# Four turns of a gated cross-attention stack: pairs of jobs joined at barriers, or two free lanes joined by a table of counts

### What does this kernel compute?

```
for a in 0..3:
    x = x + tanh(g_xattn[a]) * attention_a(layernorm(x), context)
    x = x + tanh(g_ffn[a])   * ffn_a(layernorm(x))
attention_0: 16 heads of 8, relu on q, k, v, softmax
attention_1: 16 heads of 8, adjacency bias and a mask per sequence, output projection
attention_2: 16 heads of 8, one shared mask, output projection
attention_3: one head of 64 with q, k, v from one weight, tiled 16 times, projected
ffn_0: a selu gate network and 8 selu experts 128->512->128, the best 2 weighted
ffn_1: two linear layers with activations rounded to 8 bits and ternary weights, gelu between
ffn_2: 8 silu experts with low-rank additions, hidden width 256, the best 2 weighted
ffn_3: tokens cut into 8 heads of 16, 16 gelu experts, the best 2 weighted, projected
```

### What was edited?

All four turns are in flight: `x`, its transpose and the context's transpose have one buffer per turn. The jobs are ordered by layer and then by turn (A0 of turns 0 to 3, then A1 of turns 0 to 3, ...). Each engine has two lanes, one with all attention jobs and one with all feed-forward jobs, with no barrier between jobs other than their own semaphores. The programs are cut by a bare `yield` before every wait, and `play` takes the pieces of the two lanes in the order that a table of counts gives for the engine (`a108` is 108 pieces of the attention lane); what is left of a lane at the end is then issued. On PE the table ends with `f693`, and on ACT with `f470`.

Smaller parts: `x` is loaded straight into its own buffer without a copy; the query projection of A2 is done in A2 and no longer at the end of F1; the grouped order of slots is used in A2 alone; turns 0 and 1 (before: 0 and 2) add their own query bias on VectorE in A1; the masks are loaded in other places; some buffers share memory (`cr` with `b1q`, `gate3` and `qp3` with the weight ring of F0).

```diff
-def steps(turns):
-    order = []
-    for p in range(turns // 2):
-        i, j = 2 * p, 2 * p + 1
-        order.append(((i, 0), (i - 1, 3) if p else None))
-        for n in range(4):
-            order.append(((j, n), (i, n)))
-            if n < 3:
-                order.append(((i, n + 1), (j, n)))
-    return order + [(None, (turns - 1, 3))]
...
+def jobs_of(turns):
+    return [(i, a) for a in range(4) for i in range(turns)]
+def lane(jobs, part):
+    for job in jobs:
+        yield from part(*job)
+def play(order, **lanes):
+    for g in lanes.values():
+        next(g)
+    for name, count in runs(order):
+        for _ in range(count):
+            next(lanes[name], None)
+    for g in lanes.values():
+        for _ in g:
+            pass
+def runs(order):
+    return [(word[0], int(word[1:] or 1)) for word in order.split()]
+OWN_BIAS = (0, 1)
...
+ORDER = {
+    "PE": (
+        "a108 f6 a5 f4 a3 f5 a f16 a6 f3 a4 f4 a19 f2 a2 f2 a5 f3 a4 f4 a4 f2 a7 f2 a6 f3 a4 f4 a5 f2 a3 f2 a6 f3 "
...
+        "f10 a f2 a f5 a f5 a2 f2 a4 f6 a f10 a f2 a f7 a f2 a2 f2 a4 f4 a f4 a f12 a f a f11 a2 f693 "
+    ),
...
-        x = [sb(f"x{s}", [P, NT, D]) for s in range(2)]
+        x = [sb(f"x{i}", [P, NT, D]) for i in range(turns)]
+        xT = [sb(f"xT{i}", [P, T]) for i in range(turns)]
+        cT = [sb(f"cT{i}", [P, T]) for i in range(turns)]
...
         def attention_over(eng, job):
-            last = before(job, 0)
+            last = before(job)
             if last is not None:
-                eng.wait_ge(*of("x_done", last[0], 8, 2 * last[1] + 1))
+                eng.wait_ge(*of("x_done", last[0], 2 * last[1] + 1))
...
-            for at, ff in order:
-                play((attention(*at) if at[1] < 3 else class_attention(at[0])) if at else None,
-                     layers[ff[1]](ff[0]) if ff else None)
+            play(ORDER["PE"], a=lane(jobs, lambda i, a: attention(i, a) if a < 3 else class_attention(i)),
+                 f=lane(jobs, lambda i, n: layers[n](i)))
```

More of the change, by code:

```diff
@@ L49, with slots_of @@
 LN_OF_FFN = (1, 3, 5, 7)
-def steps(turns):
-    order = []
-    for p in range(turns // 2):
-        i, j = 2 * p, 2 * p + 1
-        order.append(((i, 0), (i - 1, 3) if p else None))
-        for n in range(4):
-            order.append(((j, n), (i, n)))
-            if n < 3:
-                order.append(((i, n + 1), (j, n)))
-    return order + [(None, (turns - 1, 3))]
[L65 to L91, removed]
+def jobs_of(turns):
[15 more added lines that the diff above has]
+OWN_BIAS = (0, 1)
+def slots_of(a):
+    grouped = a == 2
     out = [("max", n) for n in range(NK + 2)] + [("shift", 0)]
@@ L101, in slots_of @@
     out += [("back", 0)] + [("exp", n) for n in range(NK + 4, 2 * NK)] + [("back", 1)]
[L102 to L105, removed]
+    return out
 def n_T(n):
@@ L129 @@
 }
+ORDER = {
[14 rows of a table added]
+    ),
+    "ACT": (
[8 rows of a table added]
+    ),
+    "DVE": (
[12 rows of a table added]
+    ),
+    "POOL": (
+        "a33 f a10 f a11 f a24 f3 a2 f a4 f a7 f3 a3 f a6 f4 a13 f a9 f a3 f a6 f5 a2 f292 "
+    ),
+    "SP": (
+        "a50 f4 "
+    ),
+}
 def flamingo(nc, A, out, turns=TURNS):
@@ L134, in flamingo @@
     ALU, ACT, AX = mybir.AluOpType, mybir.ActivationFunctionType, mybir.AxisListType
-    order = steps(turns)
+    jobs = jobs_of(turns)
     ctx = ExitStack()
@@ L163, in flamingo @@
         mhalf = sb("mhalf", [P, NT])
-        x = [sb(f"x{s}", [P, NT, D]) for s in range(2)]
+        x = [sb(f"x{i}", [P, NT, D]) for i in range(turns)]
+        xT = [sb(f"xT{i}", [P, T]) for i in range(turns)]
+        cT = [sb(f"cT{i}", [P, T]) for i in range(turns)]
+        normed = [xT[i][:].rearrange("p (t d) -> p t d", t=NT) for i in range(turns)]
         xn = [sb(f"xn{s}", [P, NT, D]) for s in range(2)]
-        xT = [sb(f"xT{s}", [P, T]) for s in range(2)]
-        cT = [sb(f"cT{s}", [P, T]) for s in range(2)]
         stats = [sb(f"stats{s}", [P, NT, 6]) for s in range(2)]
@@ L269, in place, with of @@
         def place(i, a):
-            return 6 * (i // 2) + 2 * a + i % 2
+            return turns * a + i
         def upto(name, m, n):
             return sem(name), PER_ATTENTION[name] * m + n
-        def of(name, i, per, n):
-            return sem(f"{name}_{i % 2}"), per * (i // 2) + n
+        def of(name, i, n):
+            return sem(f"{name}_{i}"), n
         def projected(i, a):
-            return 4 * (i // 2) + 2 * (a - 1) + i % 2 + 1
+            return turns * (a - 1) + i + 1
         def slot_read(m, slot):
@@ L288, in slot_read, with before @@
             return upto({"max": "max_ready", "shift": "nmT", "exp": "p_ready", "back": "att_part"}[kind], m, n + 1)
[L290 to L296, removed]
+        def before(job):
             n = jobs.index(job)
@@ L306, in attention_over @@
         def attention_over(eng, job):
-            last = before(job, 0)
+            last = before(job)
             if last is not None:
-                eng.wait_ge(*of("x_done", last[0], 8, 2 * last[1] + 1))
+                eng.wait_ge(*of("x_done", last[0], 2 * last[1] + 1))
         def experts_over(eng, job):
-            last = before(job, 1)
+            last = before(job)
             if last is not None:
-                eng.wait_ge(*of("x_done", last[0], 8, 2 * last[1] + 2))
+                eng.wait_ge(*of("x_done", last[0], 2 * last[1] + 2))
         def expert_in(eng, k):
@@ L363, in _, with query_mask_in @@
             mk = A["mask1_k"].rearrange("(n p) k -> p n k", p=P)
[L365 to L375, removed]
+            def query_mask_in(i):
+                if i:
+                    pool.wait_ge(*upto("max_ready", place(i - 1, 1), 2 * NK))
+                pool.dma_start(m1[:], mq[:, i * NT:(i + 1) * NT, :]).then_inc(sem("query_mask"), 16)
@@ L376, in bias, with key_mask_in @@
+            def key_mask_in(i):
+                if i:
+                    pool.wait_ge(sem("biased"), 2 * NK * i)
+                pool.dma_start(bfull_in, mk[:, i * NT:(i + 1) * NT, :]).then_inc(sem("key_mask"), 16)
+            def bias(to, source, adj):
+                step(pool.tensor_scalar(to[:], source[:], 0.0, NEG, ALU.is_equal, ALU.mult))
                 for b in range(NB):
-                    step(pool.tensor_tensor(to[:, 2 * b:2 * b + 2, :], to[:, 2 * b:2 * b + 2, :],
-                                            (W["adj_q"], W["adj_k"])[side][:], ALU.add))
@@ L379, in bias @@
-                pool.engine_nop().then_inc(sem(("m1f_ready", "bfull_ready")[side]), 1)
+                    step(pool.tensor_tensor(to[:, 2 * b:2 * b + 2, :], to[:, 2 * b:2 * b + 2, :], adj[:], ALU.add))
             def query_bias(i):
[L383 to L387, removed]
@@ L388, in query_bias @@
-                pool.engine_nop().then_inc(sem("b1q_ready"), 1)
+                pool.wait_ge(sem("query_mask"), 16 * (i + 1))
+                bias(m1f, m1, W["adj_q"])
+                pool.engine_nop().then_inc(sem("m1f_ready"), 1)
+                if i not in OWN_BIAS:
+                    step(pool.tensor_copy(b1q[:, 0], m1f[:]))
+                    step(pool.tensor_tensor(m1f[:], m1f[:], b1q[:, 0], ALU.subtract))
+                    step(pool.tensor_copy(b1q[:, 1], m1f[:]))
+                    pool.engine_nop().then_inc(sem("b1q_ready"), 1)
@@ L438, in attention @@
[L438 to L443, removed]
+                    yield
+                    yield from key_parts(0)
+                    yield from key_stack(0)
+                if place(i, a) == 1:
+                    yield
+                    query_mask_in(0)
+                    yield
+                    key_mask_in(0)
@@ L444, in attention @@
+                if after is not None:
+                    yield
+                    yield from key_parts(place(*after))
+                if place(i, a) == 1:
+                    yield
+                    query_bias(0)
+                    yield
+                    key_bias(0)
+                if a == 1 and i + 1 < turns:
+                    yield
+                    query_mask_in(i + 1)
+                    yield
                     query_bias(i + 1)
-                    mask_in(i + 1, 1)
@@ L446, in attention @@
                 if after is not None:
[L447 to L450, removed]
+                    yield
+                    yield from key_stack(place(*after))
+                if a == 1 and i + 1 < turns:
+                    yield
+                    key_mask_in(i + 1)
+                yield
+                root(0)
+                if a == 1 and i + 1 < turns:
+                    yield
+                    key_bias(i + 1)
@@ L461, in experts @@
                 if n == 1:
-                    for at in BIT_ROOTS:
-                        yield at
-                        root(i)
+                    for _ in range(2):
+                        yield
+                        root(1)
                 if n < 3:
-                    yield OVER[n] + 1.0
```

(159 more changed lines are left out.)

543 lines of the change are left out of this document (293 added, 250 removed), and 31 rows, old and new, of the table ORDER.

### What does the profiler show before the change?

One profiled execution on the slowest core, in us unless ns is written; L12 is line 12 of the kernel. 1 busy time (PEld: TensorE's weight loads), 2 busy tenths in 40 slices (PEclk: granted clock), 3 DMA queues, 4 the chain that ended last, 5 costly groups with the idle time before them and its releaser, 6 DMA issues.

```text
span 1863.5 us, 21139 instructions
## 1 busy us (share of the span) xinstructions
PE 1343.2 (72%) x7708; PEld 662.2 (36%) x7708; DVE 994.2 (53%) x2496; ACT 756.8 (41%) x1106; POOL 389.9 (21%) x456
## 2 busy tenths in 40 slices
PE   3458978765767897858576797876565789785756
PEld 2324545441223444521212455444122344452111
DVE  2446548657774534452643663765676453445342
ACT  0035634521414162246367563453142416224635
POOL 4424010222111000024324401021202100001524
PEclk9878988887659897968679998898675989796959
DMA  8203122121022100012422312210102110002221
GB/s 259 67 18 66 43 53 53 55 52 18 9 26 24 13 1 1 1 43 80 65 63 52 68 47 51 52 58 18 17 4 32 22 15 2 1 1 46 68 67 58
DMA packets 49223, 78.57 MB, mean 42 GB/s; under 512 B 15056, under 2 KB 34273, under 8 KB 48497
## 3 DMA queue, kind: packets, MB, share of 16 engines
q0 software_dynamic: 18752, 34.69, 8.3%
q1 hardware_dynamic: 25616, 25.25, 6.9%
q10 hardware_dynamic: 4752, 17.30, 3.2%
HBM read 52.63 MB, written 2.10 MB: 29 GB/s over the span
## 4 chain that ended last, share of the span: by engine, by line
PE 49%; DVE 23%; ACT 9%; issue 8%; DMA 5%; POOL 3%; SPq 2%; ACTq 0%; POOLq 0%; DVEq 0%
PE ps L776 7%; DVE nm L1324 5%; PE ps L641 4%; PE ps L792 4%; PE ps L887 4%; PE ps L943 3%; PE ps L877 3%; PE ps L889 3%; PE ps L932 3%; PE ps L590 2%; PE ps L595 2%; ACT hT L1177 2%; DVE xn L1254 2%; DVE acc L1465 2%; PE ps L622 2%
## 5 line engine op out<-in xcount | busy, mean ns | idle before, releaser
L1324 DVE TENSOR_REDUCE nm<-ps 128x4 f32<-128x1024 f32 x160 | 192.1, 1222 | 84.6 <-PE ps L595 83.9
L1177 ACT ACTIVATE hT<-ps,w_l_b 128x512 f32<-128x512 f32 x256 | 158.8, 684 | 105.2 <-PE ps L932 102.8
L776 PEld LDWEIGHTS ps<-l_ring,hT 128*128 128x128 f32 x1152 | 160.1, 212 | 101.0 <-issue 100.5
L776 PE MATMUL ps<-l_ring,hT 128*128 128x128 f32 x1152 | 165.2, 298 | 41.2 <-DVE acc L1465 34.1
L360 POOL TENSOR_TENSOR rstd<-vare,mhalf 128x4 f32<-128x4 f32 x40 | 40.7, 1019 | 692.1 <-DVE vare L1247 607.8
L1535 DVE SCALAR_TENSOR_TENSOR hT<-ex,rl 128x512 f32<-128x512 f32 x144 | 111.5, 785 | 132.9 <-ACT rl L1107 117.1
L792 PE MATMUL ps<-xT,l_ring 128*128 128x512 f32 x288 | 169.6, 680 | 17.7 <-DMA l_ring<-in_l_wio 9.6
L932 PE MATMUL ps<-ex,w1s 96*128 96x512 bf16 x256 | 105.1, 453 | 63.9 <-ACT hT L1177 44.2
L1055 ACT ACTIVATE pT<-ps 128x1024 f32<-128x1024 f32 x128 | 128.4, 1027 | 47.5 <-PE ps L622 46.3
L641 PE MATMUL ps<-pT,vA 128*32 128x256 f32 x1536 | 117.9, 432 | 39.9 <-ACT oT L1033 32.1
L408 POOL DMA_DIRECT2D kS<-kp x144 | 80.9, 570 | 309.4 <-PE ps L622 309.1
(11 more groups left out here) (269 smaller groups left out, 2168.2 us busy)
## 6 DMA issues: line engine op xcount, KB each, us to landing
l_ring<-in_l_wio ACTq DMA_DIRECT2D x33, 512.0 KB, 3.6
gate<-f_gate_rows POOLq DMA_DIRECT2D x64, 256.0 KB, 3.6
kS<-kp POOLq DMA_DIRECT2D x144, 64.0 KB, 4.0
qS<-qp SPq DMA_DIRECT2D x144, 64.0 KB
w_l_w<-in_l_w SPq DMA_DIRECT2D x3, 1024.0 KB
ex<-gate POOLq DMA_DIRECT2D x24, 128.0 KB, 4.5
pT<-in_l_wo SPq DMA_DIRECT2D x1, 2048.0 KB
m<-in_mask_k POOLq DMA_DIRECT2D x4, 512.0 KB, 5.0
```

Of the source, the lines that this page charges most:

```text
L776: last = pe.matmul(bank(7)[:, t * P:(t + 1) * P], hT[:, e % 2, fc, t * P:(t + 1) * P], wo[:, fc * P:(fc + 1) * P], start=fc == 0, stop=fc ...
L1177: act.activation(hid3[:, n % 8, :], bank(5 + n % 2), ACT.Gelu, bias=W["l3_b1"][:, ep:ep + 1])\
L1324: ins = dve.tensor_reduce(nm[:, 2 * b:2 * b + 2, :, j].rearrange("p t g -> p g t"), ps[:, sl:sl + 2, :].rearrange("p g (t k) -> p g t k", ...
```

### How fast was the old version?

| | before |
|---|---|
| median of 3 runs | 1866.73 us (1859.57 to 1870.88) |
| span of the profiled execution | 1863.5 us |
| TensorE (PE) busy | 1343.2 us (72%) |
| VectorE (DVE) busy | 994.2 us (53%) |
| ScalarE (ACT) busy | 756.8 us (41%) |
| GpSimd (POOL) busy | 389.9 us (21%) |
| chain that ended last | PE 49%, DVE 23%, ACT 9%, issue 8%, DMA 5% |

### Did it help?

Run time went down by 6.7%.

| | before | after |
|---|---|---|
| median | 1866.15 us (1859.57 to 1870.88, 4 runs) | 1737.53 us (1733.06 to 1742.30, 4 runs) |
| ratio to before | | 0.933 (95% interval 0.9291 to 0.9369) |
| span of the profiled execution | 1863.5 us | 1735.5 us |

The account below looks back on a forecast made before the run. The prediction took the step, as long as its slower job, to bound the kernel. 1867 us less 138 of feed-forward idle time plus 30 for attention moved from F3 gave about 1759; it forecast 1757 us, range 1680 to 1840.

Parts of the forecast that it names:

- What bounds the kernel before is the step: Whole kernel: each step holds one attention and one feed-forward job and lasts as long as the slower one.
- The change takes up to 138 us of idle time away: Feed-forward lane after F1 jobs: idle 40.6 and 28.3 us per pair of turns, about 138 us in all, removable.
- The dropped copy of `x` and the moved query projection of A2: Loading of x and A2's later query projection: a few us either way.
- attention to catch up beside F0 and F2: With four turns in flight, F1 can follow F1 while attention catches up beside F0 and F2.
- An F3 costs about 88 us: End of PE's table: nearly all four F3 now run alone; such a job took about 88 us, PE busy 54.9.
- moving attention away from F3 costs 25 to 40 us: A0 and A3 work from beside F3 moves earlier and competes for PE: 25 to 40 us lost.
- PE has room: PE beside F1: busy 45.0 of 77 us; its 1343 us of work stay, 28% of the span free.
- The rival: fixed counts that misjudge durations cost 4 us in each job: Engine queues: one lane's wait holds the other; 32 jobs lose 128 us, ending near 1890 us; slower by over 1%: 0.09.

### Why was the prediction right, and where terms of it were wrong?

The main cause of the 128 us between the profiled executions is that the feed-forward lane no longer waits for attention beside the F1 jobs: 105.5 us of its idle time are gone. The forecast was 1757 us in a range of 1680 to 1840, from a sum of 1867 - 138 + 30 that gives 1759; measured were 1737.5 us.

**What bounds the kernel before is the step, as long as its slower job.** Right. The lane of feed-forward jobs was idle for 136.9 us before, all of it after F1 jobs of 52 to 70 us that stood beside an A1 or A2 of 80 to 111 us. With attention jobs and feed-forward jobs put back into step, and everything else of the change kept, the kernel took 1890.2 us, against 1739.7 for the base of all these runs, the changed kernel with its table written anew in the same order. The idle time was 158.5 us, against 31.4.

**The change takes up to 138 us of idle time away.** Right in kind, too high: 105.5 us went. The four F1 took 255.9 us in a row, while attention had A1 of turns 2 and 3 and A2 of turn 0 still to do, from 651.9 to 950.7 us. That is why 31.4 us of waiting stay. The dropped copy of `x` and the moved query projection of A2, taken as a few us either way, weren't tried alone. The prediction looked for attention to catch up beside F0 and F2. It does so beside F0 alone: beside F2, A2 took 110 to 116 us and was done 2 to 9 us before its F2 could begin. An F0 takes 127 to 142 us and the A0 beside it about 100, so attention is a whole job further when F1 begins: A1 of turn 1 ended 11.6 us before F0 of turn 3, and 112 us after it with the steps put back. With this lead taken away during the four F0 and both lanes free afterwards the kernel took 1855.4 us, 116 above the base. Its profiled execution ended 128.5 us after the base's, and 84 of these are idle time of the lane again.

**An F3 costs about 88 us, and moving attention away from F3 costs 25 to 40 us.** This is the step that failed. The prediction had one A0 and three A3 beside the four F3 of the kernel before; the trace has one A0 and two A3. Its 88 us were the length of the window that it read, and the job in it took 82.1 us, alone. Beside other work an F3 was longer: 106.4 and 95.5 us beside A3 and 129.8 beside A0. That makes 413.7 us for four before, 343.4 now. So 70.3 us came back there, while the moved attention made F2 52.3 us longer (three F2 stand beside A2 now, at 109 to 122 us; before it was two of four, and the others took 78; the fourth F2 has three A3 beside it now and takes 94.5), F1 13.0 longer and F0 20.3 shorter. Together with 2.8 us more at the start that is a gain of 22.5 us, where the sum had a loss of 30. With A3 of three turns alone put back beside F3 the kernel took 1734.0 us, no different from its base (1739.7): 19 us off F2, 18 us onto F3. For these jobs it doesn't matter which of the two they stand beside. The 20 us by which the forecast was too high are this error of 52 us less the 33 us by which the idle time was taken too high.

**PE has room.** Right: PE is busy for 74% of the span now, 72% before, and for 64% of the time from 663 to 951 us (184 of 288), where the four F1 and the last wait stand. But its work didn't stay at 1343 us: the same 7708 matmuls kept it busy for 1286. The sum had nothing for these 57 us; what they are worth in the total, and where they come from, isn't shown.

**The rival: fixed counts that misjudge durations cost 4 us in each job.** It didn't come with this table: the time is over 150 us under its 1890. That the order in the queues can cost as much is shown by the same lanes joined in runs of 5 us, which took 2002.7 us, 263 more than the base. That run made the order coarse, though, and not the counts wrong, so what misjudged durations cost stays open.

**Four turns in flight alone gain nothing.** With the steps back the kernel was 1.3% slower than before (ratio 1.0126, 1.0076 to 1.0176). What four turns give is freedom. With two turns, while the feed-forward job of one turn runs beside the attention job of the other, the next attention job needs that feed-forward job, and the next feed-forward job needs that attention job. So both lanes must meet after every job until a new pair of turns begins, and the step is in the data. With four, an attention job needs the feed-forward job that stands four places before it in the order, and the lead can grow. This part is read from the order of the jobs.

### What carries over to other kernels?

Where two streams of jobs feed each other, look at the ratio of their lengths phase by phase: a lead can be made only where one stream's jobs are the shorter ones, and must be made before the phase in which they are the longer ones. So more items in flight pay only if the order lets one stream run ahead, and the waiting that they take away can be read off the trace beforehand, job end by job end. When the lanes are free, their order on each engine must be fine: joined in runs of 5 us they lost 263 us, more than the 150 that the freedom gave. An order taken from a measured trace did well here; how far it may be off from the durations that come wasn't measured.

### What did the hardware show?

ScalarE loads its function tables nearly twice as often beside an F2, and no cost of it is to be seen. The lines of the view of groups for ACT, after (exp of attention, silu of F2; count, busy us, ns of one):

```profile
L1138 ACT ACT_TABLE_LOAD x30 | 38.5, 1283 | 0.5
L1235 ACT ACT_TABLE_LOAD x30 | 38.5, 1283 | 0.5
```

and before:

```profile
L1055 ACT ACT_TABLE_LOAD x16 | 20.5, 1283 | 0.3
L1154 ACT ACT_TABLE_LOAD x14 | 18.0, 1283 | 0.2
```

These two lines have 30 further loads; over all lines of ACT there are 82 against 56, which is 33 us more of ACT's time. The three F2 beside A2 hold 17, 16 and 18 of them, and the first one before held 9. Still they took 112.4, 122.0 and 109.1 us, 114.5 on average, against 114.7 and 114.8 before, with ACT busy for 53 of 112 us. The finer order came with the loads, so a cost that it made good can't be ruled out. The Trainium skill, in "ScalarE activation tables: per-element evaluation and per-set limits", section "What a function is on this engine", says that two functions in different sets are one load of 1283 ns apart; by that, the trace agrees to the nanosecond.

The granted clock of TensorE was 0.63 to 0.75 in the four F1, between its levels of 1.2 and 2.4 GHz (0.5 and 1), where PE was busy for 57% to 65% of the time. It was 0.86 to 0.94 in the three F2 beside A2, where PE was busy for 84% to 87%. An F3 alone had 0.75 before and 0.75 to 0.77 after, and took 80.5 to 82.1 us. So what the F3 jobs gained is in the main that they lost their company. Beside A3, though, the time of an F3 goes with the clock: before, one took 106.4 us at 0.70 and the other 95.5 at 0.77, and with three A3 put back beside F3 they took 98.6, 95.5 and 87.9 us at 0.71, 0.75 and 0.85. Which of the two makes the other isn't shown.
